# Attention in two-step units, value mixing on 64x64 diagonal blocks, and an accumulator split over two PSUM banks

**Profiler page.** How to read it: one execution, slowest core, us unless ns; L and a number is a source line. 1 busy time by engine, 2 the same in 40 slices (tenths; PEclk the granted TensorE clock), 3 DMA queues, 4 the chain that set the end, 5 groups by cost and what they waited for, 6 DMA issues and landing times.

```text
span 1389.2 us, 34054 instructions
## 1 busy us (share of the span) xinstructions
PE 1332.2 (96%) x12776; PEld 1037.0 (75%) x12776; DVE 900.5 (65%) x1496; ACT 754.5 (54%) x2685; POOL 682.5 (49%) x719
## 2 busy tenths in 40 slices
PE   6798888999999999999999999999999999999998
PEld 3586666877778777777778777787777877777776
DVE  6657774477755777457764677547775577745775
ACT  2346664266733666256662666526663366624665
POOL 5226553266541766236652465426654176623664
PEclk9899999999999999999999999999999999999999
DMA  6214441424322342323414144142432234231332
GB/s 236 67 63 134 125 124 54 138 74 116 103 86 82 97 125 87 112 69 100 132 58 142 49 111 132 32 137 76 123 95 91 77 101 122 85 114 54 100 102 60
DMA packets 71554, 138.35 MB, mean 100 GB/s; under 512 B 15328, under 2 KB 29152, under 8 KB 71136
## 3 DMA queue, kind: packets, MB, share of 16 engines
q1 hardware_dynamic: 70400, 135.46, 33.7%
q10 hardware_dynamic: 992, 0.73, 0.2%
HBM read 73.21 MB, written 12.58 MB: 62 GB/s over the span
## 4 chain that ended last, share of the span: by engine, by line
PE 79%; DVE 7%; POOL 5%; ACT 5%; issue 3%; DMA 1%; SPq 0%; DVEq 0%; POOLq 0%
PE PROJ L898 14%; PE PROJ L899 13%; PE PROJ L900 13%; PE O L1072 13%; PE S L1042 11%; PE TR L1053 8%; ACT e_sb L596 2%; POOL e_sb L488 2%; PE S L898 2%; PE S L899 2%; PE S L900 2%; DVE S L822 1%; DVE negmax L829 1%; POOL p_cur L496 1%; PE S L982 1%
## 5 line engine op out<-in xcount | busy, mean ns | idle before, releaser
L596 ACT ACTIVATE e_sb<-S,negmax 128x128 f32<-128x128 f32 x1024 | 362.4, 369 | 127.4 <-DVE negmax L829 126.4
L488 POOL TENSOR_TENSOR e_sb<-e_sb,rinv 128x512 f32<-128x512 f32 x256 | 266.0, 1039 | 287.9 <-DVE rinv L834 262.6
L712 DVE TENSOR_TENSOR prod<-PROJ,rope_sb 128x1024 f32<-128x1024 f32 x160 | 195.5, 1222 | 86.4 <-PE PROJ L900 85.3
L1042 PEld LDWEIGHTS S<-k_stack,q_stack 64*64 64x64 f32 x5632 | 171.3, 133 | 72.0 <-issue 39.0
L822 DVE COPY_PREDICATED S<-diagonal_key,S 128x512 f32<-128x512 int8 x192 | 133.1, 693 | 124.4 <-PE S L1042 124.0
L1042 PE MATMUL S<-k_stack,q_stack 64*64 64x64 f32 (+2 forms) x5632 | 213.2, 275 | 0.0
L596 ACT ACTIVATION_READ_ACCUMULATOR e_sb<-S,negmax 128x1 f32 x1024 | 211.7, 207 | 0.0
L606 ACT ACTIVATE pt_sb<-TR 128x512 f32<-128x512 f32 x256 | 153.7, 600 | 91.1 <-PE TR L1053 87.9
L496 POOL TENSOR_SCALAR_AFFINE_SELECT p_cur<-pt_sb 128x512 f32<-128x512 f32 x256 | 163.2, 638 | 51.9 <-ACT pt_sb L606 46.6
L1053 PE MATMUL TR<-ident,e_sb 128*128 128x128 f32 x1024 | 167.6, 286 | 21.1 <-POOL e_sb L488 16.4
L829 DVE TENSOR_REDUCE negmax<-S 128x4 f32<-128x512 f32 x256 | 177.0, 691 | 8.8
(11 more groups left out here) (96 smaller groups left out, 2609.4 us busy)
## 6 DMA issues: line engine op xcount, KB each, us to landing
q_stack<-qy SPq DMA_DIRECT2D x512, 64.0 KB, 2.0
wq_ring<-wq_split_d SPq DMA_DIRECT2D x56, 512.0 KB, 3.5
wo_ring<-wo_split_d SPq DMA_DIRECT2D x56, 512.0 KB, 3.3
k_stack<-ky SPq DMA_DIRECT2D x256, 64.0 KB, 2.1
x_in<-x SPq DMA_DIRECT2D x8, 512.0 KB, 4.1
wq_split_d<-wq_ring SPq DMA_DIRECT2D x8, 512.0 KB, 3.7
wo_split_d<-wo_ring SPq DMA_DIRECT2D x8, 512.0 KB, 3.6
out<-acc SPq DMA_DIRECT2D x8, 512.0 KB, 4.9
```

The lines of the kernel that those rows point to most:

```text
L488: nc.gpsimd.tensor_tensor(e, e, r, ALU.mult).then_inc(norm_done, 1)
L596: last = nc.scalar.activation(e_sb[:, n % 2, r, :], s_heads(n, 1)[:, r, :], ACT.Exp, bias=negmax[:, n % 2, r:r + 1], accum_out=rowsum[:, n ...
L712: nc.vector.tensor_tensor(prod[:, 2 * part:2 * part + 2, :], both, rope_sb[:, :, :], ALU.mult).then_inc(prod_done, 1)
L1042: last = nc.tensor.matmul(dst[:, at:at + (blocks - 1) * step + 1:step, :], q_stack[rows, g % 2, slot, i * P + a * HP:i * P + (a + 1) * HP] ...
```

**Starting point.**

- time, median of 3 runs: 1387.43 us (1387.39 to 1390.48)
- profiled execution, its own time: 1390.95 us
- profiled execution, span: 1389.2 us
- TensorE (PE) busy: 1332.2 us, 96%
- TensorE weight loads (PEld) busy: 1037.0 us, 75%
- VectorE (DVE) busy: 900.5 us, 65%
- ScalarE (ACT) busy: 754.5 us, 54%
- GpSimd (POOL) busy: 682.5 us, 49%
- chain that ended last: PE 79%, DVE 7%, POOL 5%, ACT 5%, issue 3%
- mean granted TensorE clock: 0.991
- value products (L1072), busy: 120.1 + 116.0 + 41.7 us

**Task.**

```python
xn = _layernorm(x)
q = (xn @ Wq), k = (xn @ Wk), v = (xn @ Wv)      # split into heads, then rope on q and k
scores = einsum('bgrtd,bgsd->bgrts', q, k) / sqrt(64)
allowed = (j <= i) & (i - j < 128)
attn = softmax(where(allowed, scores, -inf))
out = einsum('bgrts,bgsd->bgrtd', attn, v)
x = x + out @ Wo + ffn(xn)        # ffn: Hadamard transforms, silu(gate) * up, down
```

**Patch.**

- The loop goes in units of two steps. In unit u TensorE does scores 2u and 2u+1, transposes 2u-2, the fillers of slot 2u, transposes 2u-1, the fillers of slot 2u+1, then the value products of both steps 2u-2 and 2u-1. The other engines' lists are reordered to match.
- The 128 queries of a step are cut into two halves `a` of 64. The unmasked term is a product over all 128 rows of P for each half; half 1 of a step with i > 0 uses `v_mix`, a new tile whose lower 64 rows come from `v[i]` and whose upper 64 from `v[i-1]`. The masked term is left to the 64x64 diagonal blocks: rows half `a` against queries half `a`, 64 rows deep. Steps with i = 0 use only the unmasked term (their masked scores are zero after the exponential), and have no mask on GpSimd.
- Half 0 of the accumulator stays in `O`, half 1 goes into `TR`, the bank of the transposes. Half 1 is copied and split first and sets its own semaphore, `tr_read`, for which the next unit's first transposes wait.
- VectorE builds `v_mix` with two copies for each of three tiles of a row. The output projections' slots move to odd ones (one to slot 24, and the next row's transposes to 25).

```diff
@@ -67,11 +67,13 @@
     NEXT = 1
-    LAST_SLOT = STEPS + 2
+    UNITS = STEPS // 2 + 1
     ROPE_SLOTS = {("q", 3, 0): (0, 2), ("q", 4, 0): (4, 6), ("k", 1, 0): (8, 10), ("q", 5, 0): (12, 14),
                   ("q", 6, 0): (16, 18), ("q", 7, 0): (20, 22), ("k", 0, NEXT): (26, 28), ("q", 0, NEXT): (30, 32)}
     X_SLOT = 24
+    WO_SLOTS = {TT * g + TT + 3 + 2 * part: (g, part) for g in range(NKV - 1) for part in range(2)}
+    WO_SLOTS[X_SLOT] = WO_SLOTS.pop(X_SLOT + 1)
     WQ_SPLIT_IN_FFN = {1: 2, 3: 3}
     WQ_SPLIT_SLOT = {2: 4, 9: 5, 13: 6, 18: 7}
...
@@ -120,6 +120,12 @@
     def place(*what):
         return TURN[what] % 2, TURN[what] + 1
+
+    def masks_upto(n):
+
+        return n - n // TT
+
+    MASKS = masks_upto(STEPS - 1)
     def stacked(b, g, semaphores, each):
...
@@ -203,8 +210,15 @@
         S = ctx.enter_context(nc.psum_tensor("S", [P, 2, 2, 2, 2 * P], fp32))
         TR = ctx.enter_context(nc.psum_tensor("TR", [P, REP, P], fp32))
         O = ctx.enter_context(nc.psum_tensor("O", [P, 512], fp32))
+        O_half = [O[:, 0:2 * P].rearrange("p (s m q) -> p s m q", s=2, m=2),
+                  TR[:, 0:2, :].rearrange("p s (m q) -> p s m q", m=2)]
         PROJ = ctx.enter_context(nc.psum_tensor("PROJ", [P, 2, 512], fp32))
         S4 = S[:, :, :, :, :].rearrange("p a b h k -> p (a b) (h k)")
+
+        def o_half(part, i, a):
+
+            tokens = o_p[part][:, :, i * P:(i + 2) * P].rearrange("p m (s a q) -> p m s a q", s=2, a=2)
+            return tokens[:, :, :, a, :]
         def s_heads(n, which):
...
@@ -511,15 +527,22 @@
                 wait_apart(pool, "pool", out_stored, b * 16 + 16)
                 nc.gpsimd.tensor_copy(acc[:, :, :], x_in[:, :, :]).then_inc(acc_init, 1)
                 rotate(b, "q", 2)
-                for n in range(STEPS + 2):
-                    if 1 <= n <= STEPS:
-                        normalise(n - 1)
-                    for kind, m, row in rope_jobs(b, n - 1, 1):
+                for u in range(UNITS):
+                    if u:
+                        normalise(2 * u - 1)
+                    if u < TT - 1:
+                        value_step(u + 1)
+                    for n in (2 * u - 2, 2 * u - 1):
+                        for kind, m, row in rope_jobs(b, n, 1):
+                            rotate(row, kind, m)
+                    for n in (2 * u - 2, 2 * u - 1):
+                        if n >= 0 and n % TT:
+                            mask(n)
+                    if u < UNITS - 1:
+                        normalise(2 * u)
+                for n in (2 * UNITS - 2, 2 * UNITS - 1):
+                    for kind, m, row in rope_jobs(b, n, 1):
                         rotate(row, kind, m)
-                    if n >= 2:
-                        mask(n - 2)
-                    if n in (0, 2, 4):
-                        value_step(1 + n // 2)
         @block.scalar
         def _(act):
...
@@ -608,9 +631,9 @@
                 def o_copy(pair):
                     i = 2 * pair % TT
                     act.wait_ge(pv_done, b * STEPS + 2 * pair + 2)
-                    nc.scalar.activation(o_p[0][:, :, i * P:(i + 2) * P],
-                                         O[:, :].rearrange("p (m q) -> p m q", m=2), ACT.Copy
-                                         ).then_inc(o_copied, 1)
+                    for a in (1, 0):
+                        nc.scalar.activation(o_half(0, i, a), O_half[a].rearrange("p s m q -> p m s q"), ACT.Copy
+                                             ).then_inc(o_copied, 1)
                 def h_high(j):
                     act.wait_ge(h_done, b * FT + j + 1)
...
@@ -639,27 +662,33 @@
                 v_copy(0)
                 v_copy(1)
-                for n in range(LAST_SLOT + 1):
+                def read_fillers(n):
                     for kind, row, m, part in fillers(b, n):
                         if kind == "v":
                             v_copy(part)
-                        elif kind == "x" and part == 0:
+                        elif kind == "x":
                             x_high(row, part)
-                    if 2 <= n <= STEPS + 1:
-                        t_copy(n - 2)
-                    if n < STEPS:
-                        exps(n)
-                    if n == STEPS - 1 and b + 1 < BATCH:
+
+                for u in range(UNITS):
+                    if u:
+                        t_copy(2 * u - 2)
+                    if u < UNITS - 1:
+                        exps(2 * u)
+                    read_fillers(2 * u)
+                    if u:
+                        t_copy(2 * u - 1)
+                    if u < UNITS - 1:
+                        exps(2 * u + 1)
+                    if u == UNITS - 1 and b + 1 < BATCH:
                         load_table(ACT.Silu)
-                    for kind, row, m, part in fillers(b, n):
-                        if kind == "x" and part == 1:
-                            x_high(row, part)
-                    if n >= 4 and n % 2 == 0:
-                        o_copy((n - 4) // 2)
-                    if not b and n in WQ_SPLIT_SLOT:
-                        wq_high(WQ_SPLIT_SLOT[n])
-                    if not b and n in WO_SPLIT_SLOT:
-                        wo_high(WO_SPLIT_SLOT[n])
+                    read_fillers(2 * u + 1)
+                    if u:
+                        o_copy(u - 1)
+                    for n in (2 * u, 2 * u + 1):
+                        if not b and n in WQ_SPLIT_SLOT:
+                            wq_high(WQ_SPLIT_SLOT[n])
+                        if not b and n in WO_SPLIT_SLOT:
+                            wo_high(WO_SPLIT_SLOT[n])
         @block.vector
         def _(dve):
...
@@ -714,9 +743,9 @@
             def o_low(row, pair):
                 i = 2 * pair % TT
-                dve.wait_ge(o_copied, (row * STEPS) // 2 + pair + 1)
-                low(o_p[1][:, :, i * P:(i + 2) * P], O[:, :].rearrange("p (m q) -> p m q", m=2),
-                    o_p[0][:, :, i * P:(i + 2) * P]).then_inc(o_split, 1)
+                for a, done in ((1, tr_read), (0, o_split)):
+                    dve.wait_ge(o_copied, row * STEPS + 2 * pair + 2 - a)
+                    low(o_half(1, i, a), O_half[a].rearrange("p s m q -> p m s q"), o_half(0, i, a)).then_inc(done, 1)
             def wq_low(m):
                 dve.wait_ge(wq_hi_done, m + 1)
...
@@ -862,31 +891,42 @@
                 nc.vector.tensor_tensor(acc[:, :, :], S4[:, :, 0:C], acc[:, :, :], ALU.add).then_inc(ffn_added, 1)
                 dve.wait_ge(ffn_added, b + 1)
-                for n in range(LAST_SLOT + 1):
-                    early = n % 2
-                    if 1 <= n <= STEPS and early:
-                        inverse_sum(n - 1)
-                    if n < STEPS:
-                        fold(n)
-                    if 1 <= n <= STEPS and not early:
-                        inverse_sum(n - 1)
-                    if n >= 5 and n % 2:
-                        o_low(b, (n - 5) // 2)
-                    if not b and n in WQ_SPLIT_SLOT:
-                        wq_low(WQ_SPLIT_SLOT[n])
-                    if not b and n in WO_SPLIT_SLOT:
-                        wo_low(WO_SPLIT_SLOT[n])
-                    if n == 1 and b + 1 < BATCH:
-                        row_rstd(b + 1)
-                    if X_SLOT - TT <= n < X_SLOT and b + 1 < BATCH:
-                        row_normalised(b + 1, n - X_SLOT + TT)
-                    for kind, row, m, part in fillers(b, n):
-                        if kind == "wo":
-                            wo_add(row, m, part)
-                        elif kind == "x":
-                            x_low(row, part)
-                        elif kind != "v":
-                            products(row, kind, m, part)
+                def value_mix(i):
+
+                    dve.wait_ge(v_done, b * TT + i + 1)
+                    HP = P // 2
+                    nc.vector.tensor_copy(v_mix[0:HP, i - 1, :], v_sb[0:HP, i, :])
+                    nc.vector.tensor_copy(v_mix[HP:P, i - 1, :], v_sb[HP:P, i - 1, :]).then_inc(v_mixed, 1)
+
+                for u in range(UNITS):
+                    if u:
+                        inverse_sum(2 * u - 1)
+                    if u >= 2:
+                        o_low(b, u - 2)
+                    if u < UNITS - 1:
+                        fold(2 * u)
+                        fold(2 * u + 1)
+                    if u < TT - 1:
+                        value_mix(u + 1)
+                    if u < UNITS - 1:
+                        inverse_sum(2 * u)
+                    for n in (2 * u, 2 * u + 1):
+                        if n == 1 and b + 1 < BATCH:
+                            row_rstd(b + 1)
+                        if X_SLOT - TT <= n < X_SLOT and b + 1 < BATCH:
+                            row_normalised(b + 1, n - X_SLOT + TT)
+                        for kind, row, m, part in fillers(b, n):
+                            if kind == "wo":
+                                wo_add(row, m, part)
```

(94 more changed lines are left out.)

**Predicted.** TensorE, busy 96% of the span, was taken to bound the attention stage; 0.36 us saved in each of 128 units, 46 us, less about 10 us lost at row starts and in row 0, gave 1352 us, between 1330 and 1388.

**Outcome.** Run time went down by 3.9%.

The kernel after takes 1334.00 us (median of 4 runs, 1333.90 to 1335.08), the kernel before 1387.41 us: a ratio of 0.961, with a 95% interval of 0.9594 to 0.9626. That is 53.4 us less. The profiled execution of before took 3.5 us more than its median, so differences between the two traces add up to a little more than that (57.7 us between the spans).

What follows compares the result with a forecast made beforehand.

Steps and rivals of the forecast that it cites:

- three terms of the sum: TensorE's path: cheaper value products, scores back to back (together 0.36 us a unit, 46 us saved), against about 10 us lost.
- the value product: TensorE's masked term: 64-row blocks four at a time cost about 0.21 us instead of 0.43, saving 0.3 us a unit.
- the order: TensorE's scores: two steps' scores back to back save one change of shape, under 0.1 us a unit.
- starts of rows and row 0: Few fillers between copy and value products in first units, and row 0's weight splits: about 10 us lost.
- 0.49 us for a masked value term: TensorE's value product before: one step's masked term with its start, about 0.43 us in the run.
- The loop through ScalarE and VectorE: Copies, splits, folds, exponentials: about 6.2 us against TensorE's 6.5; split of half 1, about 0.9, hidden under two 0.82 scores.
- The rival way: ScalarE and VectorE handovers make a unit 7.1 us, 0.25 more, ending near 1419 us; chance of slower 0.13.

**Why the prediction was right, and where it missed.**

The forecast was 1352 us with a range of 1330 to 1388; measured were 1334.0. The direction was right, the gain was under-sized (35 forecast, 53.4 measured). All three terms of the sum missed in size, and the misses partly cancelled, so that the time lies in the range partly by luck: the value product was to bring 38 us and brought about 17, the order 8 and brought about 37, and starts of rows and row 0 were to lose 10, where row 0 gained.

**Main cause.** The larger part of the gain is the order of the work, not the cheaper value product. With the order alone, and the value product, accumulator, copy and split of before, the kernel took 1351.5 us, 37.6 less than before; the new value product brought another 17.5. (The two add up to 55.1 and not 53.4, as before took 1389.1 us beside the first and 1387.4 beside the kernel after.) In the middle of a row a unit of two steps took 7.18 us before (mean of 6.85 and 7.52), 6.87 with the order alone, and 6.57 after. What the order saves there is changes of TensorE's tile shape. A unit went through scores (64x64 tiles), transposes and filler (128x128), scores, transposes and filler, value products (128x64): five changes. In the new order, two scores, transposes, filler, transposes, filler, value products, there are three. One change costs 0.155 us: with the same matmuls of the value product arranged so that 64 of the units had two changes more, these took 1.82 us instead of 1.51, and the kernel 18.1 us more. Two changes fewer are thus 0.31 us a unit, just the difference between 7.18 and 6.87.

That price was isolated for changes between 128x64 and 64x64 tiles; the order removes changes between 64x64 and 128x128. For these the timelines show it where it should lie: with the order alone two scores took 1.49 us instead of 1.64, a filler between transposes 1.48 instead of 1.58, and the transposes behind it 0.36 instead of 0.41, together 0.30 us. And with the second scores moved back behind the first filler, a unit of the kernel after took 0.85 us more, of which 0.51 were idle time and 0.34 were not.

Over the whole kernel the account is looser. Two changes fewer in 128 units would be an estimated 40 us, close to the 37.6, but the traces of the order alone show 11.3 us saved in row 0, 4.6 in most later rows (16 units) and none in the last. Why the last row saved nothing was not isolated.

The Trainium skill says the same on the page "TensorEngine Tiling (Array Packing)", section "Key Properties": changing the tiling mode drains TensorE, going to another tile of the same mode does not. The traces agree, with the 0.155 us as the size here: the four-at-a-time 64x64 blocks follow each other, and the scores behind them, at 0.11 us, while the first of them stands 0.32 us behind a group of 128x64 matmuls that otherwise follow at 0.22.

**The step that failed: "scores back to back save one change of shape, under 0.1 us".** It mis-sized one term, and miscounted. The price of a change is 0.155 us, and the order saves two of them, 0.31 us a unit where at most 0.1 was forecast. The second one was not counted at all: the filler of the even slots now stands between two transposes of its own shape. The trace of before had a part of the price in it: its value matmuls followed each other at 0.43 us from 702.27 on, and the scores, which start at 703.66, followed the last of them at 0.53:

```profile
703.13 0.60 PE L1072 MATMUL O<-p_cur,v_step 128*64 128x256 f32 x4
```

The forecast also took 6.85 us as the length of a unit, which is the shorter of two kinds; the mean is 7.18. Its 0.49 us for a masked value term is the row of the unmasked one, which has as many columns, so that the sum does not change by it.

**The value product: right for the matmuls, too high for the net.** The 64x64 blocks do run four at a time: with the masked term over 128 rows instead, all else as after, the kernel took 1372.1 us, 38.1 more, close to the forecast's 0.3 us a unit, or 38 us. But the forecast put cutting the queries in halves at nothing, and it costs 20.6 us (the kernel with 128-row masked terms in halves against the one with the order alone). By rows of the two traces it is 1.3 us in row 0 and mostly 2.6 in a later one. Of these 2.6 about 0.6 lie in the third unit, where TensorE waits 1.9 us for `v_mix` and with the order alone 1.4 us for a mask, about 1.2 at the row's end, where a wait for the split of half 1 has no scores above it, and the rest in the units, whose value product takes 1.95 us for 1.88 in matmuls half as wide. No run takes these parts away one by one. The pair of steps with two masked terms fell to 1.51 us, where 1.45 was forecast, as the step to 64x64 tiles inside it is a change of shape too (the one from there to the scores is gone in exchange, and two scores took 1.43 us instead of 1.49); the pair with one fell by 0.15, where 0.2 was forecast. Net, the value product brought 17.5 us, not 38.

The new bank itself has a reason that the Trainium skill gives on the same page, section "Gotcha 1: PSUM Pressure": different row tiles have to write to different PSUM banks. No run here had both halves in one bank.

**The loop through ScalarE and VectorE: the mechanism was right, the slack was thinner than said.** The forecast had 0.9 us from the value product to the split of half 1, under two scores of 0.82 each. It is 1.08 us to the end of the splitting and 1.23 us up to the start of the transposes, the latter shown where only one score stands in between. The two scores last 1.24 or 1.43 us in turn. So it is hidden with almost nothing to spare. Reading half 0 first made the chain 1.57 us and the kernel 18.6 us slower; with a single score above it, together with two changes of shape more, the kernel took 1453.0 us. The rival way, a loop of 7.1 us a unit, did not come: units take 6.57 us. Its price of 1419 us was wrong too, since before took 7.18 us a unit in the mean, and a loop of 7.1 would have cost nothing.

**"The first units of each row and row 0 should lose about 10 us": wrong in sign for row 0.** Row 0, whose ScalarE and VectorE also split weights, went from 185.9 to 172.0 us, 13.8 less, while a later row gained 7.0 or 5.4. The order alone gave 11.3 of it. The waits as a whole do not explain it: before, transposes in row 0 stood 10.5 us waiting for GpSimd's normalised exponentials, and after, 13.1 us waiting for the split of half 1. But 5.7 of the 6.8 us by which row 0 gained more than row 1 lie at its end: from the scores of its last unit to the next row's first it took 68.6 us before, where the next row took 61.7, and after 60.5, where the next row took 59.3. There TensorE stood 1.7 us waiting for a split and 1.5 us for a mask before the change, and then the granted clock fell. From 230 to 240 us it was 0.66, and the same kind of matmul is 0.63 us long in its first part (0.43 from start to start) and 0.40 at the end (0.24 from start to start):

```profile
233.91 0.63 PE L898 MATMUL PROJ<-xt_hi,wgu_hi 128*128 128x512 f32 x1
...
239.43 0.40 PE L898 MATMUL PROJ<-xt_hi,wgu_hi 128*128 128x512 f32 x1
```

```profile
230.00:240.00 10.00, 9.45 (x38) 7.03 (x39) 1.98 (x3) 1.19 (x2) 0.50 (x1) 0.66 0.30 99
```

The line gives the stretch of before: its length, the busy times and instruction counts of TensorE, its weight loads, VectorE, ScalarE and GpSimd, then the granted clock. The long matmuls stand between about 230.5 and 236.5 us, 6 us at roughly half speed, which is an estimated 3 us lost. After the change the clock was 1.00 from 120 us to the end of this row. So part of row 0's gain comes with waits and a low clock in the one execution of before that was profiled; no run divides it. That the first units of a row lose was right, but small: the first four took 24.9 us before and 25.2 after, the third of them 7.39 with TensorE idle for about 2.2 us until `v_mix` is there.

**What to carry to other kernels.**

Where matmuls of several tile shapes share TensorE, write down the sequence of shapes of one round of the loop and count the changes; each cost 0.155 us here, and a new order, which put same-shaped work side by side and took five changes down to three, was the larger part of the gain. Then check the round on the other engines: the same pairing of scores, put into TensorE's list alone, made the kernel 78 us slower, as the exponentials that free the bank stood too late in ScalarE's list. Where one stage's result lies in a PSUM bank that another stage waits for, read that bank first: reading it second made the chain 0.34 us longer and the kernel 18.6 us slower over 128 rounds.

**What was not expected of the hardware.**

- A change of tile shape costs TensorE 0.155 us even where no wait for data is shown. The matmuls' rows have no idle time there, only a longer distance to the next start; the weight loads' rows have 0.17 us without a load. With one change from 128x64 into 64x64 tiles in each of 128 units there are 128 such gaps, and with 64 such changes more there are 192.
- A kernel in which TensorE waits more can also get a lower clock. With scores paired on TensorE alone, row 0 had stretches of 10 us in which it was busy for 6.6 to 6.9 us, and the granted clock was lower there: 0.66 of full speed from 170 to 180 us of the span, 0.81 and 0.84 in the two stretches after it, where it had stood at 1.00 from 160 to 170 with TensorE busy for 9.93 us. At 1.00 the stretch ran at 2.4 GHz throughout, below it a part of it at 1.2 GHz. From 200 to 210 us it was busy for 9.58 us at 0.67, and from 210 to 220 us for 7.01 us at 1.00. The mean over the whole run was 0.976, against 0.991 before, so part of the 78 us that this kernel lost is the clock's; how much was not isolated.

```profile
160.00:170.00 10.00, 9.93 (x110) 7.66 (x108) 5.38 (x11) 6.16 (x22) 5.74 (x6) 1.00 0.37 94
170.00:180.00 10.00, 6.80 (x66) 5.13 (x60) 4.78 (x9) 3.50 (x17) 3.30 (x4) 0.66 0.27 92
180.00:190.00 10.00, 6.58 (x72) 5.41 (x69) 5.82 (x10) 3.39 (x12) 5.08 (x5) 0.81 0.44 144
```

These are windows of that kernel: the stretch, its length, then busy time and instructions of TensorE, its weight loads, VectorE, ScalarE and GpSimd, the granted clock, the DMA share and GB/s.
